# A four-layer network on one core: another order of the recurrent layer's rounds, its additions on TensorE, gate rows and logits around the norm

**Trace summary.** How to read it: one execution, slowest core, us unless ns; L and a number is a source line. 1 busy time by engine, 2 the same in 40 slices (tenths; PEclk the granted TensorE clock), 3 DMA queues, 4 the chain that set the end, 5 groups by cost and what they waited for, 6 DMA issues and landing times.

```text
span 4468.6 us, 78513 instructions
## 1 busy us (share of the span) xinstructions
PE 3940.5 (88%) x25157; PEld 2641.7 (59%) x25157; DVE 3348.0 (75%) x12187; ACT 2219.7 (50%) x6877; POOL 1349.0 (30%) x1117
## 2 busy tenths in 40 slices
PE   6999999999999987989989978977764999899835
PEld 5777777777777764656654433334443566555533
DVE  6888888888888868865769976766667777688571
ACT  4777777777777751125764433321112222377501
POOL 1333333333333320014537855521110000122107
PEclk9999999999999998987999989987666999899857
DMA  2000000000000020000000000000001000000103
GB/s 112 2 2 2 2 2 2 2 2 2 2 1 2 2 83 1 1 1 2 2 2 0 0 10 1 1 1 1 1 1 58 1 1 1 1 2 2 39 20 56
DMA packets 20342, 46.56 MB, mean 10 GB/s; under 512 B 1248, under 2 KB 17632, under 8 KB 18656
## 3 DMA queue, kind: packets, MB, share of 16 engines
q1 hardware_dynamic: 13792, 35.25, 2.1%
q0 software_dynamic: 6144, 6.30, 0.8%
HBM read 33.15 MB, written 8.39 MB: 9 GB/s over the span
## 4 chain that ended last, share of the span: by engine, by line
PE 69%; DVE 14%; issue 7%; ACT 6%; POOL 3%; DMA 0%; POOLq 0%; DVEq 0%; ACTq 0%; SPq 0%
PE ps L414 9%; PE ps L452 8%; PE ps L169 7%; PE ps L397 6%; PE ps L438 5%; PE ps L1227 5%; PE ps L1202 3%; PE ps L1204 3%; PE ps L2066 3%; DVE gbbc L1836 2%; PE ps L1797 2%; PE ps L841 2%; PE ps L1784 2%; PE ps L2122 2%; DVE gbbc L1825 2%
## 5 line engine op out<-in xcount | busy, mean ns | idle before, releaser
L529 DVE CUSTOM_DVE_ANT_0 T<-ps,C 128x128 f32<-128x128 f32 x2048 | 451.2, 287 | 0.0
L676 POOL TENSOR_TENSOR T<-T 128x512 f32<-128x512 f32 x256 | 260.8, 1039 | 536.7 <-DVE T L565 536.7
L676 POOL TENSOR_TENSOR W<-W,T 128x512 f32<-128x512 f32 x256 | 260.8, 1040 | 520.8 <-DVE T L565 520.8
L414 PE MATMUL ps<-T 64*128 64x128 f32 (+1 forms) x4096 | 405.3, 337 | 1.7 <-DVE T L529 1.7
L540 DVE COPY_PREDICATED W<-gbbc,ps 128x512 f32<-128x512 int32 x512 | 342.8, 722 | 81.9 <-PE ps L169 81.9
L623 ACT ACTIVATE W<-T 128x128 f32<-128x128 f32 x1024 | 396.0, 391 | 1.7 <-DVE T L550 1.7
L623 ACT ACTIVATE T<-T 128x128 f32<-128x128 f32 x1024 | 396.1, 391 | 0.5 <-DVE T L550 0.5
L452 PE MATMUL ps<-W,gbbc 128*64 128x256 f32 x3072 | 388.0, 388 | 2.6 <-ACT T L640 2.6
L414 PEld LDWEIGHTS ps<-T 64*128 64x128 f32 x4096 | 344.1, 187 | 63.2 <-issue 42.5
L169 PE MATMUL ps<-C,T 128*128 128x128 f32 (+1 forms) x1649 | 272.1, 305 | 99.7 <-DVE T L304 43.4
L169 PEld LDWEIGHTS ps<-C,T 128*128 128x128 f32 (+1 forms) x1649 | 198.7, 146 | 184.5 <-DVE T L304 46.8
(11 more groups left out here) (369 smaller groups left out, 8960.5 us busy)
## 6 DMA issues: line engine op xcount, KB each, us to landing
W<-in_l1f_dram SPq DMA_DIRECT2D x1, 6152.0 KB, 24.2
W<-in_l0a_dram SPq DMA_DIRECT2D x1, 5172.5 KB, 24.5
W<-in_l2f_dram SPq DMA_DIRECT2D x1, 3160.0 KB, 10.3
W<-in_l3f_dram SPq DMA_DIRECT2D x1, 3076.0 KB, 17.2
W<-in_sm_dram SPq DMA_DIRECT2D x1, 2729.0 KB, 9.7
W<-in_l0f_dram SPq DMA_DIRECT2D x1, 2256.0 KB, 29.1
X<-in_x_dram SPq DMA_DIRECT2D x1, 2048.0 KB, 12.7
out_dram<-X SPq DMA_DIRECT2D x1, 2048.0 KB, 8.7
```

The costliest lines, as they stand in the source:

```text
L414: m = e.matmul(o, q[r, 256 * c + 128 * qt:256 * c + 128 * qt + 128], kt[r, 0:w_], start=True, stop=True)
L529: done(e.tensor_tensor_reduce(sm[:, at:at + 128], src, m, 1.0, -3.0e38, ALU.add, ALU.max, mx[:, col:col + 1]), s["masked"], x == (3 if ban ...
L676: e.tensor_tensor(pr, pr, a.rins[i % 4][:, c:c + 4].unsqueeze(2).broadcast_to([P, 4, 128]), ALU.mult).then_inc(s["norm"].sem, 1)
```

**Timings so far.**

| | us |
|---|---|
| median of 3 runs | 4447.09 |
| lowest and highest | 4437.59, 4460.19 |
| the profiled execution, its own time | 4470.4 |
| its span in the profile | 4468.6 |
| PE busy, whole span | 3940.5 (88%) |
| DVE busy, whole span | 3348.0 (75%) |
| POOL busy, whole span | 1349.0 (30%) |

**Task.**

```python
def _L2_attn_ref(x, ...):
    x_last = jnp.pad(x, ((0, 0), (1, 0), (0, 0)))[:, :t]
    dxa = x_last - x
    xm = x + dxa * miu_x
    lora_h = jnp.tanh(xm @ A_lora).reshape(b, t, 5, -1)
    miu = lambda_ + jnp.einsum('btfi,fic->fbtc', lora_h, B_lora)
    xx = x[None] + dxa[None] * miu
    w_in, k_in, v_in, r_in, g_in = xx
    k = k_in @ Wk.T
    v = v_in @ Wv.T
    r = r_in @ Wr.T
    g = jax.nn.silu(g_in @ Wg.T)
    w = td_miu + jnp.tanh(w_in @ td_A) @ td_B
    y = _wkv6(to_heads(r), to_heads(k), to_heads(v), to_heads(w), u)
    # S = diag(exp(-exp(w_t))) S + k_t^T v_t;  y_t = r_t @ (S + u * k_t^T v_t)
    ...
# around each feed-forward part:
h = _layernorm(x, axis=-1) * (1 + cb) + sb
x = x + gb * ffn(h, ...)       # layers 0, 2, 3: the ffn begins with logits = h @ Wg
```

**Change tried.** In the recurrent layer the front of a pair starts three slots earlier, in the last slots of the round before; DVE's mix step stands one slot behind the projection that it reads and writes the input itself; POOL's addition of x is gone, and PE multiplies each of the five weights with x and with the input in one accumulation group. The output products of a pair are issued in the next round behind its second level, with a second pair of `AT` buffers, and the statistics of the outputs stand in levels 5 to 8, two at a time. Ahead of the three gated feed-forward parts the logits are issued between the norm's transposes, and the gate rows behind them, by a matmul of the broadcast gate column with the identity.

```diff
-def gate_rows_dve(k, g, e, *ends):
...
 def gate_rows_pe(k, g, e):
+
     for h in range(4):
-        e.wait_ge(*k.s_diag(4 * g.no + h + 1))
         past(e, k.s_rows, 4 * g.no + h - 1)
-        e.matmul(k.bank[7 - h % 2][:, :], k.C["ones"], g.scr[h % 2], start=True, stop=True).then_inc(k.s_row.sem, 1)
+        for j in range(4):
+            b = 4 * h + j
+            done(e.matmul(k.bank[7 - h % 2][:, 128 * j:128 * j + 128], g.col[:, b:b + 1].broadcast_to([P, 128]),
+                          k.C["ident"], start=True, stop=True), k.s_row, j == 3)
...
-def layernorm_pe(k, n, e):
+def layernorm_pe(k, n, e, logits=None):
     for i in range(NT):
...
         transpose(k, e, k.bank[c % 4][:, 128 * j:128 * j + 128], n.xn[i % 8]).then_inc(k.s_turned.sem, 1)
+        if logits is not None and c > 1 and j % 2:
+            logits(2 * (c - 2) + j // 2)
+    for b in range(12, 16) if logits is not None else ():
+        logits(b)
...
+def logits_pe(k, f, e):
...
+    def batch(b):
+        if b == 0:
+            e.wait_ge(*f.ends[1])
+        e.wait_ge(*k.s_h(16 * f.no + b + 1))
+        for i in (2 * b, 2 * b + 1):
+            done(e.matmul(k.bank[4][:, n * i:n * i + n], k.HT[:, 128 * i:128 * i + 128], wg, start=True, stop=True),
+                 f.s["logits"], i == NT - 1)
...
 def rwkv_rounds(front, pairs):
...
+    f = front(0)
+    for _ in range(LEAD):
+        next(f)
     for B in range(9):
-        f = front(B) if B < 8 else iter(())
         p = pairs(B - 1) if B >= 1 else iter(())
-        for j in range(14):
+        for j in range(SLOTS):
+            if j == SLOTS - LEAD:
+                for _ in f:
+                    pass
+                f = front(B + 1) if B < 7 else iter(())
             next(f, None)
             if j % 3 != 2:
                 next(p, None)
...
+    def proj_x(i, rows, wt, q):
+
+        u = 13 * B + i
+        bk = k.bank[4 + u % 3]
+        past(e, *taken(f, *divmod(u - 3, 13)))
+        e.matmul(bk[0:rows, :], wt, x, start=True, stop=False)
+        past(e, *taken(f, B, MIX + q))
+        e.matmul(bk[0:rows, :], wt, f.xin[q], start=False, stop=True).then_inc(s["proj"].sem, 1)
...
-    proj(KP, (128, 0, 512, w["WkT"], xk))
-    e.wait_ge(*s["mix"](5 * B + 4))
+    proj_x(KP, 128, w["WkT"], 1)
...
 def rwkv_pairs_pe(k, f, e, B):
...
+        if i == 1 and B:
+            rwkv_y_pe(k, f, e, B - 1)
         yield
...
 def rwkv_front_dve(k, f, e, B):
...
     yield
     yield
+    yield
     for q in range(5):
         yield
-        n = 5 * B + q
         past(e, *filled(f, B, MIX + q))
-        past(e, s["mix"], n - 1)
-        e.scalar_tensor_tensor(out=f.tmp[n % 2], in0=bank(MIX + q)[:, :], scalar=w["lam"][:, q:q + 1], in1=dx,
+        past(e, *filled(f, B - 1, (TDA, KP, VP, RP, GP)[q]))
+        e.scalar_tensor_tensor(out=f.xin[q], in0=bank(MIX + q)[:, :], scalar=w["lam"][:, q:q + 1], in1=dx,
                                op0=ALU.add, op1=ALU.mult).then_inc(s["rd"].sem, 1)
...
 def rwkv_pairs_dve(k, f, e, B):
...
-        if B and i >= 2:
-            rwkv_stats(k, f, e, B - 1, i - 2)
+        if B and i >= 5:
+            rwkv_stats(k, f, e, B - 1, 2 * i - 10)
+            rwkv_stats(k, f, e, B - 1, 2 * i - 9)
...
 def rwkv_front_pool(k, f, e, B):
...
-    for q in range(5):
-        yield
-        past(e, *taken(f, B, MIX + q))
-        past(e, *filled(f, B - 1, (TDA, KP, VP, RP, GP)[q]))
-        e.tensor_tensor(f.xin[q], f.tmp[(5 * B + q) % 2], x, ALU.add).then_inc(s["mix"].sem, 1)
-    for q in range(6):
+    for q in range(13):
         yield
...
+            layernorm_pe(k, ln[5], e, logits_pe(k, f3, e))
             gate_rows_pe(k, g2, e)
-            layernorm_pe(k, ln[5], e)
             moe_pe(k, f3, e)
...
-            gate_rows_dve(k, g2, e, done_by(5))
             layernorm_dve(k, ln[5], e)
```

More of the change, by code:

```diff
@@ L155, in setup @@
     k.s_var, k.s_std = one("s_var"), one("s_std")
-    k.s_diag, k.s_row, k.s_rows = (one(f"s_gate_{n}") for n in ("diag", "row", "rows"))
+    k.s_row, k.s_rows = (one(f"s_gate_{n}") for n in ("row", "rows"))
     k.s_mexp, k.s_msT, k.s_mmm, k.s_mod = (one(f"s_mod_{n}") for n in ("exp", "sT", "mm", "mod"))
@@ L237, in modulation_dve, with gate_rows_plan @@
     e.tensor_tensor(g, a, b, ALU.mult).then_inc(k.s_mod.sem, 1)
-def gate_rows_plan(k, l, no, region):
+def gate_rows_plan(k, l, no):
     g = K()
     g.l, g.no = l, no
-    n = region.at
-    g.scr = region.many(2, 512)
-    region.at = n
     g.col = k.modT[:, 96 * l + 80:96 * l + 96]
     return g
-def gate_rows_dve(k, g, e, *ends):
[L254 to L262, removed]
 def gate_rows_pe(k, g, e):
     for h in range(4):
-        e.wait_ge(*k.s_diag(4 * g.no + h + 1))
         past(e, k.s_rows, 4 * g.no + h - 1)
-        e.matmul(k.bank[7 - h % 2][:, :], k.C["ones"], g.scr[h % 2], start=True, stop=True).then_inc(k.s_row.sem, 1)
+        for j in range(4):
+            b = 4 * h + j
+            done(e.matmul(k.bank[7 - h % 2][:, 128 * j:128 * j + 128], g.col[:, b:b + 1].broadcast_to([P, 128]),
+                          k.C["ident"], start=True, stop=True), k.s_row, j == 3)
 def gate_rows_act(k, g, e):
@@ L1078, in rank @@
     c.then(q.tensor_reduce(out, C4, AX, ALU.add))
[L1081 to L1084, removed]
+def logits_pe(k, f, e):
+    n = 8 if f.l == 3 else 16
+    wg = f.w["gk"] if f.l == 0 else f.w["wg"]
+    def batch(b):
[5 more added lines that the diff above has]
+                 f.s["logits"], i == NT - 1)
+    return batch
 def gate_groups_plan(k, f, r, spare):
@@ L1184, in moe_pe @@
         e.wait_ge(sem, v)
-    scores_tok_pe(k, e, w["gk"] if l == 0 else w["wg"], 16, s["logits"])
     e.wait_ge(*s["comb"](1))
+    e.wait_ge(*k.s_rows(4 * f.gate.no + 4))
     if l == 2:
@@ L1234, in moe_act @@
     gate_groups_act(k, f, e)
+    gate_rows_act(k, f.gate, e)
     for sem, v in f.ends:
@@ L1399, in pick_pe @@
         e.wait_ge(sem, v)
-    scores_tok_pe(k, e, w["wg"], 8, s["logits"])
+    e.wait_ge(*k.s_rows(4 * f.gate.no + 4))
     e.matmul(k.bank[7][:, 0:128], k.C["ones"], k.C["tri"], start=True, stop=True)
@@ L1999, in rwkv_plan @@
     r, r1, rw = Region(k.T, TW), Region(k.W1, width(L1F)), Region(k.W2, width(L2F))
-    f.s = sems(k, "r1", **dict.fromkeys(("zero", "proj", "ra", "rd", "mix", "decay", "lev", "prod", "merge", "off",
+    f.s = sems(k, "r1", **dict.fromkeys(("zero", "proj", "ra", "rd", "decay", "lev", "prod", "merge", "off",
         "ym", "yo", "st", "dx", "xm", "one", "rk", "var", "std"), 0))
@@ L2005, in rwkv_plan @@
     f.mvy, f.sd = r.get(128), r.get(64)
-    f.dxa, f.xm, f.lor, f.lor4, f.tmp = r.many(2, 512), r.get(512), r.get(512), r.get(512), r.many(2, 512)
+    f.dxa, f.xm, f.lor, f.lor4 = r.many(2, 512), r.get(512), r.get(512), r.get(512)
     f.xin = rw.many(5, 512)
@@ L2009, in rwkv_plan @@
     f.Pq, f.Qq, f.Rr, f.Kr, f.TT = rw.get(512), rw.get(512), r.many(2, 512), r.many(2, 512), r.many(2, 512)
-    f.AT = r1.many(2, 512)
+    f.AT = [r1.many(2, 512) for _ in range(2)]
     f.off = [r1.many(2, 256) for _ in range(2)]
@@ L2040, in merged @@
     return f.s["merge"], 16 * B + 2 * i + hd + 1
+SLOTS, LEAD = 14, 3
 def rwkv_rounds(front, pairs):
+    f = front(0)
+    for _ in range(LEAD):
+        next(f)
     for B in range(9):
-        f = front(B) if B < 8 else iter(())
         p = pairs(B - 1) if B >= 1 else iter(())
-        for j in range(14):
+        for j in range(SLOTS):
[3 more added lines that the diff above has]
+                f = front(B + 1) if B < 7 else iter(())
             next(f, None)
@@ L2051, in rwkv_rounds @@
                 next(p, None)
-        for _ in f:
-            pass
         for _ in p:
@@ L2059, in rwkv_front_pe @@
     w, s = f.w, f.s
+    x = k.HT[:, 512 * B:512 * B + 512]
     def proj(i, *parts):
@@ L2066, in proj, with proj_t @@
             done(e.matmul(bk[0:rows, c0:c1], a, b, start=True, stop=True), s["proj"], j == len(parts) - 1)
-    xw, xk, xv, xr, xg = f.xin
+    def proj_x(i, rows, wt, q):
[5 more added lines that the diff above has]
+        e.matmul(bk[0:rows, :], wt, f.xin[q], start=False, stop=True).then_inc(s["proj"].sem, 1)
+    def proj_t(i, wt, q):
+        u = 13 * B + i
+        bk = k.bank[4 + u % 3]
+        past(e, *taken(f, *divmod(u - 3, 13)))
+        past(e, *taken(f, B, MIX + q))
+        for j in range(4):
+            c = slice(128 * j, 128 * j + 128)
+            e.matmul(bk[:, c], x[:, c], wt, start=True, stop=False)
+            done(e.matmul(bk[:, c], f.xin[q][:, c], wt, start=False, stop=True), s["proj"], j == 3)
     e.wait_ge(*s["xm"](B + 1))
@@ L2080, in rwkv_front_pe @@
             proj(MIX + q, (128, 0, 512, w["B"][0:32, 512:640], f.lor4[0:32, :]))
-    e.wait_ge(*s["mix"](5 * B + 1))
     yield
-    proj(TDA, (64, 0, 512, w["tdA"], xw))
+    proj_x(TDA, 64, w["tdA"], 0)
     past(e, *taken(f, B, TDA))
@@ L2086, in rwkv_front_pe @@
     proj(TDB, (128, 0, 512, w["tdB"][0:64, :], f.wA[0:64, :]))
-    e.wait_ge(*s["mix"](5 * B + 2))
     yield
```

(62 more changed lines are left out.)

**Forecast.** The prediction took TensorE to bound the changed recurrent round at 39.5 us. Seven rounds giving 55 us and three hand-overs giving 23 us made 4447 - 78 = 4369 us, range 4325 to 4412 us.

**After the run.** The edit saved 2.8% of the run time.

The changed kernel takes 4335.26 us (median; 4313.29 to 4343.13) against 4453.64 us for the kernel before: a ratio of 0.9724, with a 95% interval of 0.9668 to 0.9779. The profiled executions span 4333.2 and 4468.6 us; the profiled execution of the kernel before (4470.4 us) lies 17 us above its median, so its rounds may be a little longer than usual.

A forecast was written before the change was run, and what follows sets the result against it.

The forecast's parts named there:

- TensorE and VectorE wait for each other in turn: Recurrent rounds before: neither engine full; TensorE idle 2.85 us before a level's products, VectorE 2.10 us before its mix step.
- VectorE falls to about 29 us per round: Recurrent rounds: with GpSimd's five additions gone, VectorE's busy time falls from 32.88 to about 29 us.
- TensorE then bounds the round: Recurrent rounds: five further passes, 5.6 us per round, bring TensorE to an estimated 34 us at the upper clock.
- The round would take 39.5 us: Recurrent layer: a steady round goes from about 47 us to 39.5 us, bounded by TensorE.
- 15% of waits and slow clock: Recurrent rounds: allowance of some 15% on TensorE's estimated 34 us, giving 39.5 us.
- counter-case: Recurrent rounds: TensorE stays at half clock, rounds take 60 us, kernel near 4515 us; chance of a slower kernel 0.04.
- 7.9 us per round: Recurrent layer: claimed gain of each of seven full rounds, 55 us together.
- The hand-overs ahead of the gated feed-forward parts of layers 0, 2 and 3 give 9 + 9 + 5 us: Three hand-overs: gate rows (6.28 us) go behind the norm, logits (12.39 us) fill gaps between transposes; 23 us gained.
- The sum: Whole kernel: 55 us from rounds and 23 us from hand-overs, 4447 - 78 = 4369 us.

**Why the prediction was right, and which size it missed.**

The main cause is the new order of the recurrent layer's rounds. Of 16.4 us that a round lost (50.0 to 33.56, mean of six in one profile each), the order alone brought 12.2 and the additions on TensorE 4.2, whichever was put in first: with the new order but GpSimd's additions kept the round took 37.75 us, with the additions on TensorE in the old order 45.8. The rounds explain 107 us of the difference between the profiles, the three hand-overs 17.

**What bounds the rounds before: TensorE and VectorE wait for each other in turn, and the new order ends it.** Right, and shown. With VectorE's mix step alone put back into the slot of the projection that it reads, the round took 39.55 us, 6.0 more; VectorE's wait for it rose from 23.9 to 54.7 us in six rounds, and TensorE's idle time ahead of the level products from 11.1 to 36.4. With the output products alone put back into their own round it took 36.87 us, 3.3 more. The remaining 2.9 of the 12.2 would be the early front, the statistics or an overlap of the parts; that is left open.

**VectorE falls to about 29 us per round.** It fell to 27.6, from 32.8. A kernel that issues all of TensorE's new passes and still keeps GpSimd's additions shows the reason: its rounds took 37.39 us, 3.8 more than the changed kernel's, and a level's second multiplication took 884 ns in the mean instead of 417; beside an addition of GpSimd it took 1.49 us. Of the 3.8 us, 2.6 are idle time of TensorE ahead of the products, which wait for that multiplication, and 1.2 are TensorE's same work at a clock of 0.91 instead of 0.96. So the additions pay by leaving VectorE alone, not by keeping TensorE busy, and not by sparing TensorE a wait for GpSimd, since the profile of that kernel puts none down to it. The Trainium skill (SBUF — State Buffer, section Who interferes with whom) says that a VectorE instruction with two inputs in SBUF contends with a GpSimd instruction that reads SBUF. This trace agrees: the multiplication has two such inputs, and 884 against 417 ns is its price here.

**TensorE then bounds the round.** Right, and shown: with the pass over x issued twice, its busy time and the round both grew by 5.08 us.

**The round would take 39.5 us: 34 of TensorE's work and about 15% of waits and slow clock.** This is the step that failed, in size. TensorE needed 31.0 us and the round 33.56, with 8% of idle time and a granted clock of 0.96. The round before was mis-sized too: the one that was read took 47 us, the mean of six was 50.0, since three of them ran at a clock of 0.65 to 0.72.

A circle of waits costs twice: the idle time itself, and TensorE's work at the lower of its two levels (1.2 and 2.4 GHz). Per round, TensorE's idle time fell from 14.3 to 2.5 us, 11.8 less. Its old work fell from 35.7 to an estimated 26.0 us (31.0 less the 5.08 of the new passes), 9.7 less, as the clock rose from 0.72 to 0.96. The new passes took 5.1 of that back: 16.4 in all. Read the same way, with the 15% taken as waits, the forecast had 8.8 us for the idle time, 4.3 for the clock (32.69 down to 34 less 5.6) and 5.6 for the passes. So it had less than half of what the clock gave, and that is the larger part of what it missed. Its own counter-case held the better figure: 24.5 us of old work at full speed, with 5.6 for the passes, makes 30.1, near the 31.0 that were measured. The 7.9 us per round of the forecast are a slip besides; 47 less 39.5 is 7.5.

The Trainium skill (TensorE: Matmul & The Clock Gate, section Loop structure matters more than you think) says that the loop nest decides whether matmuls stay at the upper clock: they do when they follow back-to-back, and do not with a long wait for a DMA between them. These rounds agree, with waits for VectorE in the place of the DMA: 0.72 with those waits, and 0.96 without most of them. The counter-case, TensorE staying at half clock and the kernel near 4515 us, did not come.

**The hand-overs ahead of the gated feed-forward parts of layers 0, 2 and 3 give 9 + 9 + 5 us.** Measured: 9.3, 1.6 and 6.5. In layer 2 the step failed because the logits, moved forward, need their weights earlier. The load is issued when the norm's statistics end, as before the change, and landed 11.43 us later; TensorE stood idle 7.42 us for it in the middle of the transposes. Without that wait the place would have gained about 9 us (1.6 and 7.4), an estimate that no run tests. In layer 3 the gate rows stand ahead of the routing's first answer, as forecast; VectorE waited 6.49 us there. The forecast had no term for the clock at these places, and there it fell: in layer 0 TensorE was busy 20.54 of the 21.80 us at a granted clock of 0.50 (0.73 before), in layer 2 the clock was 0.50 (0.66 before).

**The sum.** Forecast 4369 us, measured 4335.26, inside the range of 4325 to 4412 but near its lower end: 118 us were gained by the medians, and 78 forecast. The rounds gave more than the forecast, 107 us of the profiles' difference instead of 55, and layer 2's hand-over less. The profiles differ by 135 us, 17 more than the medians, so some of the 107 may belong to the one execution that was profiled before.

**What to carry to other kernels.**

Where two engines wait for each other in every slot, let each consumer trail its producer by one slot and give the shared result a second buffer: with VectorE's mix step one slot behind its projection instead of beside it, all else alike, a round was 6.0 us shorter. Price the granted clock with the idle time, over several rounds and not one. When work is moved forward, ask which load it now waits for: here it cost 7.42 us of a forecast gain of 9.

**What the runs showed of the hardware that was not expected.**

With the new order but GpSimd's additions kept, TensorE's clock differed from round to round over the same program. Counted from ScalarE's gate activations, the rounds took 33.6 us at a granted clock of 0.95 and 41.5 us at 0.75 in turn, with TensorE busy for 27.1 and 33.8 us. Counted from TensorE's product with a 128x32 weight, they took 37.5 us at 0.90 and 37.6 us at 0.78, with TensorE busy for 28.6 and 32.3. So the two lengths are a matter of where a round is taken to begin; what holds from either is that the clock repeats every two rounds and not every round.

With 222 instead of about 199 matrix instructions per round, the added sums overwritten, the alternation was gone, at 0.91 and 37.4 us: the added work was free in the mean (37.39 against 37.75).
